# Small products behind the next pair's first filter, in the fourth chunk's bank, and ScalarE's first exp directly behind the flag

## The chip, the cores and the metric

One core of a Trainium2 chip runs the whole program. The metric is device time in microseconds (us). Of the kernel before there are three timed runs, and one more execution that the hardware profiler recorded. TensorE is called PE below, VectorE DVE, ScalarE ACT, GpSimd POOL and SyncE SP, as in the profile.

## The reference

A graph layer of the SchNet kind, for 64 batches of 128 nodes, all in fp32:

```python
h  = relu(layernorm(x))                                   # (64, 128, 128)
g  = exp(coeff * (adj[:, :, :, None] - offsets)**2)        # 64 Gaussians of every distance
f  = softplus(g @ W1.T + b1) - ln2                         # first filter, 128 features
Wf = (f @ W2.T + b2) * adj[..., None] * adj[..., None]     # second filter, masked twice
rf = h @ Wa.T
y  = einsum('bjf,bijf->bif', rf, Wf)                       # sum over the neighbours j
y  = (softplus(y @ Wd1.T + bd1) - ln2) @ Wd2.T + bd2
out = x + y
```

The filters are computed for 64 x 128 x 128 pairs of nodes; everything else is small.

## The kernel before, in words

**Tiling.** A batch (b, 0 to 63) is cut into 8 pairs (p), counted through as g = 8b + p. A pair is 2048 (i, j) couples, held as four chunks (c = 0 to 3) of 512. Two couples share the 128 partitions, 64 Gaussians each, so a filter product uses one half of PE's rows, and products of the two halves run beside each other. fp32 products are two MATMUL records each.

**One pair, engine by engine.** ACT computes the squares of the distances and their Gaussians, for two pairs in one instruction (L514, L519), then exp of z (`exp_z`, L525) and ln (`ln_z`, L533, which writes `h`), one instruction of 128x2048 each per pair. PE computes z of pair g+2 (`filter1`, L607, four products into the four banks of `z_ps`) and the second filter of pair g: for each chunk c a `low(c)` (L611) on the lower rows and a `high(c)` (L617) on the upper rows, both into bank c of `filt_ps`. POOL multiplies the squared distances by `rf` (`factor`, L290, two tiles per pair, a ring of four tiles). DVE multiplies bank c by the factor (`product`, L385), which frees the bank, and sums the product of the chunk before (L393).

**The order on PE in a pair** (`pair`, `begin` and `third`): `low(0)` is issued at the end of the pair before; then `low(1)`, `high(0)`, [in pairs 2 and 5: the slot], `filter1` of g+2, `low(2)`, `high(1)`, `low(3)`, `high(2)`, `low(0)` of g+1, `high(3)`. Each `low(c)` waits until DVE has taken bank c of the pair before (`filt_taken`). `filter1` waits for `z_taken`, which exp of z of pair g+1 sets, and for the Gaussians.

**The slots.** The small products of a batch are done in two places. In pair 2 (`SLOT_FIRST`) PE transposes the normalised x of the next batch (L622) and multiplies the sums of the batch before by Wd1 (`hidden`, L629); in pair 5 (`SLOT_SECOND`) it projects x (`project`, L625) and computes the output (`output`, L633, L634). They use all 128 rows of PE and write `slot_a` and `slot_b`, which lie in bank 2 of `filt_ps`. DVE takes them behind the product of chunk 0 and the sum of chunk 3 of the pair before: L357, L358, L350 in pair 2, L364, L353 in pair 5. `low(2)` of that pair then waits for `slot_done` (L657, L659), since it overwrites the bank. In pair 3 ACT takes exp of the hidden layer (`exp_hidden`, L542, 128x128) behind ln of z of pair 3 and ahead of exp of z of pair 4; it waits for DVE's L358. In pair 4 it takes ln (L546).

**DMA.** SP loads the squared distances, 1 MB per pair, broadcast to 128 partitions (`sq_wide`, L209, a ring of four pairs), each load when POOL has done with that place of the ring, and in pair 2 it stores the next batch's squares (L206). ACT issues the loads of the distances, two of 256 KB per pair (`dist_wide`, L496, a ring of eight pairs).

**The start.** ACT takes the squares and Gaussians of pairs 0 and 1 (L501, L506) and issues 12 loads of distances between and behind them; then the squares of pairs 2 and 3, whose loads SP issues; then it reads a flag (L585) that says whether exp of z can overflow, branches, and takes exp of z of pair 0. With these inputs the safe branch runs.

## Time and profile before

| | |
|---|---|
| median of the three runs | 2967.95 us (2956.71 to 2977.28) |
| the profiled execution: its time, its span | 2972.84 us, 2971.0 us |
| granted TensorE clock, mean | 0.995 |
| busy: PE, DVE, ACT, POOL | 96%, 91%, 97%, 85% of the span |
| moved by DMA | 822.99 MB, mean 277 GB/s |
| chain that ended last, by engine | PE 37%, DMA 25%, POOL 14%, issue 10%, DVE 7%, SP's queue 6% |

In three more stretches of the trace, from one batch's first ln of z to another's:

| batches | from, to (us) | length | POOL waited for loads of `sq_wide` |
|---|---|---|---|
| 14 to 20 | 672.5, 989.4 | 316.90 | 0 |
| 21 to 24 | 989.4, 1170.6 | 181.20 | 17.9 us, 12 times |
| 25 to 27 | 1170.6, 1306.4 | 135.80 | 0 |

The span runs from the first to the last instruction of the one profiled execution; its time is 1.84 us longer. Busy time is a union of instruction times, so an engine at 97% has hardly a free place, but what it waits for in the rest decides where time can be had. The chain goes back from the last instruction to what released it, again and again; "issue" is time in which the engine waited for nothing that the profile shows.

### The profile page before, as it was taken

The page shows a single profiled execution, that of the slowest core. Times are in us where ns is not written, and L with a number is a line of the kernel's source. Part 1 is how long each engine was busy: PE and PEld are TensorE (multiplying, and loading weights), DVE is VectorE, ACT ScalarE, POOL GpSimd, SP SyncE. Part 2 cuts the span into 40 slices and gives each one's busy share as a digit, 9 for nine tenths or more (in the row PEclk, how much of TensorE's full clock was granted, in tenths as well). Part 3 has the DMA queues.
Part 4 walks back from the last instruction along what each step waited for, and adds up shares of the span by engine and source line. Part 5 has one row for each costly group of instructions (what it writes and reads, how often), then busy time and mean ns, then how long its engine had stood idle before and what let it go on. Part 6 is the DMA issues. An engine that isn't in the chain of part 4 may idle for free.

```text
span 2971.0 us, 56288 instructions
## 1 busy us (share of the span) xinstructions
PE 2854.2 (96%) x12873; PEld 1812.0 (61%) x12873; DVE 2703.5 (91%) x4624; ACT 2868.1 (97%) x1669; POOL 2520.1 (85%) x1348
## 2 busy tenths in 40 slices
PE   6999999999999999999999999999999999999998
PEld 3666666666666666665566666666666666666664
DVE  4999999999999999998899999999999999999998
ACT  7999999999999999999899999999999999999996
POOL 4888888888888889888888988888889888889886
PEclk9999999999999999999999999999999999999999
DMA  9999999999999999999999999999999999999992
GB/s 257 276 288 277 285 281 277 299 284 290 290 283 278 270 280 300 290 258 264 267 284 277 285 280 284 284 279 275 280 279 293 295 278 282 294 270 288 292 286 100
DMA packets 192677, 822.99 MB, mean 277 GB/s; under 512 B 28688, under 2 KB 61456, under 8 KB 127120
## 3 DMA queue, kind: packets, MB, share of 16 engines
q1 hardware_dynamic: 111376, 556.35, 61.8%
q10 hardware_dynamic: 81280, 266.40, 35.8%
q8 instruction: 7, 0.11, 0.0%
q14 instruction: 14, 0.11, 0.0%
HBM read 814.25 MB, written 8.39 MB: 277 GB/s over the span
## 4 chain that ended last, share of the span: by engine, by line
PE 37%; DMA 25%; POOL 14%; issue 10%; DVE 7%; SPq 6%; DVEq 1%; POOLq 0%; ACT 0%; ACTq 0%
DMA sq_wide<-squares 22%; PE filt_ps L617 17%; POOL factor L290 12%; PE z_ps L607 11%; PE filt_ps L611 9%; SPq L206 5%; DVE product L385 3%; DMA squares<-adj_sq 3%; DVE yt L393 3%; SPq L209 1%; POOL rstd L274 0%; DMA dist_wide<-distances 0%; DVE zd_low L358 0%; POOL x_bd L263 0%; DVE zd_over L357 0%
## 5 line engine op out<-in xcount | busy, mean ns | idle before, releaser
L290 POOL TENSOR_TENSOR factor<-sq_wide,rft 128x1024 f32<-128x1024 f32 x1024 | 2402.5, 2363 | 426.5 <-DMA sq_wide<-squares 276.4
L611 PE MATMUL filt_ps<-h,weights_sb 64*128 64x512 f32 x4096 | 1871.9, 595 | 82.7 <-DVE xnt L350 57.4
L617 PE MATMUL filt_ps<-h,weights_sb 64*128 64x512 f32 x4096 | 1903.4, 599 | 0.1
L385 DVE SCALAR_TENSOR_TENSOR product<-filt_ps,b_col,factor 128x512 f32<-128x512 f32 x2048 | 1524.9, 745 | 247.0 <-PE filt_ps L617 210.5
L393 DVE TENSOR_REDUCE yt<-product 128x4 f32<-128x512 f32 x2048 | 1385.5, 679 | 2.3 <-issue 2.3
L611 PEld LDWEIGHTS filt_ps<-h,weights_sb 64*128 64x128 f32 x4096 | 747.8, 187 | 597.3 <-issue 374.9
L607 PE MATMUL z_ps<-gauss,weights_sb 64*128 64x512 f32 x4096 | 1098.9, 597 | 12.6 <-ACT soft L525 12.5
L525 ACT ACTIVATE soft<-z_ps,weights_sb 128x2048 f32<-128x2048 f32 x512 | 1004.8, 1962 | 44.7 <-PE z_ps L607 44.1
L533 ACT ACTIVATE h<-soft 128x2048 f32<-128x2048 f32 x512 | 974.5, 1903 | 11.7 <-PE filt_ps L617 11.6
L607 PEld LDWEIGHTS z_ps<-gauss,weights_sb 64*128 64x128 f32 x4096 | 563.7, 187 | 299.2 <-issue 81.4
L617 PEld LDWEIGHTS filt_ps<-h,weights_sb 64*128 64x128 f32 x4096 | 635.1, 185 | 140.7 <-PE filt_ps L611 0.9
L514 ACT ACTIVATE sq<-dist_wide,weights_sb 128x2048 f32<-128x2048 f32 x255 | 509.0, 1996 | 9.6 <-DMA dist_wide<-distances 9.6
L519 ACT ACTIVATE gauss<-sq 128x2048 f32<-128x2048 f32 x255 | 486.3, 1907 | 0.0
L625 PEld LDWEIGHTS filt_ps<-xnt,weights_sb 128*128 128x128 f32 x128 | 19.0, 188 | 48.9 <-DVE product L385 48.0
L542 ACT ACTIVATE soft_d<-zd_low 128x128 f32<-128x128 f32 x65 | 20.0, 308 | 24.9 <-DVE zd_low L358 24.9
L622 PEld LDWEIGHTS filt_ps<-weights_sb,xn 128*128 128x128 f32 x64 | 9.0, 141 | 50.5 <-issue 38.7
L274 POOL TENSOR_TENSOR rstd<-var_eps,power_col 128x1 f32<-128x1 f32 x64 | 35.3, 552 | 2.7 <-DMA weights_sb<-weights 2.7
L625 PE MATMUL filt_ps<-xnt,weights_sb 128*128 128x128 f32 x128 | 31.2, 326 | 0.1
L269 POOL TENSOR_TENSOR adj_sq<-adj_sb 128x128 f32<-128x128 f32 x64 | 25.7, 402 | 5.8 <-DMA adj_sb<-distances 5.8
L629 PE MATMUL filt_ps<-yt,weights_sb 128*128 128x128 f32 x130 | 26.0, 282 | 3.9 <-DVE yt L393 3.9
L263 POOL TENSOR_TENSOR x_bd<-x_sb,weights_sb 128x128 f32<-128x128 f32 x64 | 29.3, 458 | 0.0
L633 PE MATMUL filt_ps<-weights_sb,zd_over 128*128 128x128 f32 x130 | 25.6, 279 | 2.4 <-ACT hd L546 2.4
(40 smaller groups left out, 328.9 us busy)
## 6 DMA issues: line engine op xcount, KB each, us to landing
sq_wide<-squares SPq DMA_DIRECT2D x512, 1024.0 KB, 15.2
dist_wide<-distances ACTq DMA_DIRECT2D x1016, 256.0 KB, 9.0
squares<-adj_sq SPq DMA_DIRECT2D x512, 8.0 KB
x_sb<-x_t SPq DMA_DIRECT2D x64, 64.0 KB, 9.6
adj_sb<-distances SPq DMA_DIRECT2D x64, 64.0 KB, 16.5
out_t<-out_sb SPq DMA_DIRECT2D x64, 64.0 KB, 16.1
dist_wide<-distances SPq DMA_DIRECT2D x8, 256.0 KB, 6.2
weights_sb<-weights SPq DMA_DIRECT2D x1, 545.5 KB, 6.1
```

What stands on the lines that cost most here:

```text
L206: sp.dma_start(to, rows).then_inc(squares_stored, 16)
L290: nc.gpsimd.tensor_tensor(factor[:, n % R_RING, :, :].rearrange("p u (c j) -> p u c j", c=GROUPS), sq_wide[:, p % RING, :, n % 2, :].rearr ...
L385: nc.vector.scalar_tensor_tensor(out=product[:, c, :], in0=filt_ps[:, c, :], scalar=b2_col[:, 0:1], in1=factor[:, n % R_RING, c % 2, :], o ...
L393: nc.vector.tensor_reduce(yt[:, odd, first:first + (GROUPS - 1) * ROWS + 1:ROWS], product[:, c, :].rearrange("p (r j) -> p r j", r=GROUPS) ...
L514: nc.scalar.activation(sq[:, :, :, :], dist_wide[:, d:d + 2, :, :], ACT.Square, bias=offs_col[:, 0:1]).then_inc(sq_done, 1)
L519: nc.scalar.activation(gauss[:, p % 4:p % 4 + 2, :, :], sq[:, :, :, :], ACT.Exp, scale=COEFF).then_inc(gauss_done, 1)
L525: nc.scalar.activation(soft[:, buf, :], z_all, ACT.Exp, bias=b1_col[:, 0:1]).then_inc(z_taken if safe_z else exp_done, 1)
L533: nc.scalar.activation(h[:, buf, :, :].rearrange("p c e -> p (c e)"), soft[:, buf, :], ACT.Ln, bias=0.5, scale=0.5).then_inc(h_done, 1)
L607: return nc.tensor.matmul(z_ps[:, c, :], w1_sb[rows, :], gauss[rows, p % 4, t, :], start=True, stop=True)
L611: return nc.tensor.matmul(filt_ps[:, c, :], w2_sb[0:M, :], h[0:M, buf, c, :], start=True, stop=False).then_inc(half_done, 1)
L617: return nc.tensor.matmul(filt_ps[:, c, :], w2_sb[M:P, :], h[M:P, buf, c, :], start=False, stop=True).then_inc(filt_ready, 1)
L625: nc.tensor.matmul(to, wa_sb[:, :], xnt[:, :], start=True, stop=True).then_inc(slot_ready, 1)
```

## The change

The slot moves on PE from between `high(0)` and `filter1` to behind `filter1`, and its two places move from bank 2 to bank 3 of `filt_ps`. So the wait for `slot_done` moves from `low(2)` to `low(3)` (`third` becomes `fourth`). Ahead of `low(2)` PE now waits, in every pair, until DVE has taken bank 3 of the pair before, where it waited for bank 2; `low(3)` has no such wait any more. At the start ACT reads the flag and takes exp of z of pair 0 first, and then the squares of pairs 2 and 3 and all 12 loads of distances (`second_loads`). DVE's, POOL's and SP's programs stay the same.

```diff
--- before.py
+++ after.py
@@ -115,7 +115,7 @@
         z_ps = ps("z_ps", [P, CHUNKS, HALF])
         filt_ps = ps("filt_ps", [P, CHUNKS, HALF])
         z_all = z_ps[:, :, :].rearrange("p c e -> p (c e)")
-        slot_a, slot_b = filt_ps[:, CHUNKS - 2, 0:P], filt_ps[:, CHUNKS - 2, P:2 * P]
+        slot_a, slot_b = filt_ps[:, CHUNKS - 1, 0:P], filt_ps[:, CHUNKS - 1, P:2 * P]
         first_ps = filt_ps[:, 0, 0:P]
         bound_ps = filt_ps[0:1, 1, 0:P]
         b2_ps = filt_ps[:, 2, 0:P]
@@ -570,27 +570,32 @@
                     if follows(p + 1):
                         exp_z(g + 1, (p + 1) % 2, safe_z)
 
+            def second_loads():
+                squares_of_two(0, 2)
+                for p in range(4, D_RING + 2):
+
+                    if p >= D_RING:
+                        act.wait_ge(sq_done, p - D_RING + 1)
+                    load_dist(p // PAIRS, p % PAIRS)
+
             nc.scalar.preload_act_table_set("natural_log_exp_and_others")
             act.wait_ge(cleared, 4)
             act.wait_ge(weights_in, WEIGHTS)
             for p in range(2):
                 first_square(p)
                 first_gaussians(p)
-                act.wait_ge(sq_done, p + 1)
-                load_dist(0, p + RING)
-            for p in range(RING + 2, D_RING + 2):
-                load_dist(p // PAIRS, p % PAIRS)
-            squares_of_two(0, 2)
             act.wait_ge(flag_set, 1)
             safe = act.value_load(z_safe[0:1, 0:1], min_val=0, max_val=1)
             with act.If(safe > 0):
                 exp_z(0, 0, True)
+                second_loads()
                 with act.Fori(0, B - 2) as b:
                     batch(b, None, True)
                 batch(B - 2, PAIRS, True)
                 batch(B - 1, 0, True)
             with act.Else():
                 exp_z(0, 0, False)
+                second_loads()
                 with act.Fori(0, B - 2) as b:
                     batch(b, None, False)
                 batch(B - 2, PAIRS, False)
@@ -650,14 +655,13 @@
                 pe.wait_ge(filt_taken, TAKEN_CREDIT - 3 + CHUNKS * g)
                 low(buf, 0)
 
-            def third(b, p, g, last):
-
-                pe.wait_ge(filt_taken, TAKEN_CREDIT - 1 + CHUNKS * g)
+            def fourth(b, p, g, last):
+
                 if p == SLOT_FIRST:
                     pe.wait_ge(slot_done, slots_before(b) + 2 - last)
                 if p == SLOT_SECOND:
                     pe.wait_ge(slot_done, slots_before(b) + 4 - 2 * last)
-                low(p % 2, 2)
+                low(p % 2, 3)
 
             def pair(b, odd, p, last):
 
@@ -669,10 +673,6 @@
                 pe.wait_ge(filt_taken, TAKEN_CREDIT - 2 + CHUNKS * g)
                 low(buf, 1)
                 high(buf, 0, halves + 1)
-                if p in (SLOT_FIRST, SLOT_SECOND):
-
-                    pe.wait_ge(filt_taken, TAKEN_CREDIT - 1 + CHUNKS * g)
-                    slot(b, odd, p, last)
                 if more:
 
                     pe.wait_ge(z_taken, g + 2)
@@ -681,10 +681,13 @@
                     filter1(ahead, 1)
                     filter1(ahead, 2).then_inc(z_ready, 1)
                     filter1(ahead, 3).then_inc(z_ready, 1)
-                third(b, p, g, last)
+                pe.wait_ge(filt_taken, TAKEN_CREDIT + CHUNKS * g)
+                if p in (SLOT_FIRST, SLOT_SECOND):
+
+                    slot(b, odd, p, last)
+                low(buf, 2)
                 high(buf, 1, halves + 2)
-                pe.wait_ge(filt_taken, TAKEN_CREDIT + CHUNKS * g)
-                low(buf, 3)
+                fourth(b, p, g, last)
                 high(buf, 2, halves + 3)
                 if not last or p + 1 < PAIRS:
                     begin(g + 1, 1 - buf)
```

On PE, pair 2 of a batch (`SLOT_FIRST`). Before, from the end of `high(0)` to `low(2)`; `xn` marks the transpose and `yt` the hidden layer's product:

```order
L617 MATMUL filt_ps<-h,weights_sb 128x512 [waits half_done]
L674 REGISTER_ALU
L621 REGISTER_ALU [waits filt_taken]
L622 MATMUL filt_ps<-weights_sb,xn 128x128 [waits xn_done]
L628 ISA
L629 MATMUL filt_ps<-yt,weights_sb 128x128 [waits summed]
L678 REGISTER_ALU
L679 REGISTER_ALU [waits z_taken]
L607 MATMUL z_ps<-gauss,weights_sb 128x512 [waits gauss_done]
L607 MATMUL z_ps<-gauss,weights_sb 128x512 x3
L657 REGISTER_ALU [waits filt_taken]
L611 MATMUL filt_ps<-h,weights_sb 128x512 [waits slot_done]
```

After, from `filter1` to `low(3)`:

```order
L612 MATMUL z_ps<-gauss,weights_sb 128x512 x3
L684 REGISTER_ALU
L626 REGISTER_ALU [waits filt_taken]
L627 MATMUL filt_ps<-weights_sb,xn 128x128 [waits xn_done]
L633 ISA
L634 MATMUL filt_ps<-yt,weights_sb 128x128 [waits summed]
L616 MATMUL filt_ps<-h,weights_sb 128x512
L621 REGISTER_ALU
L622 MATMUL filt_ps<-h,weights_sb 128x512 [waits half_done]
L661 REGISTER_ALU
L616 MATMUL filt_ps<-h,weights_sb 128x512 [waits slot_done]
```

The two small products stand behind `filter1` (L612), `low(2)` follows them without a wait for the slot, and the wait stands at `low(3)`. Pair 5 changes in the same way.

On PE, an ordinary pair, the two `low` behind `filter1`. Before:

```order
L607 MATMUL z_ps<-gauss,weights_sb 128x512 x3
L655 REGISTER_ALU
L611 MATMUL filt_ps<-h,weights_sb 128x512 [waits filt_taken]
L616 REGISTER_ALU
L617 MATMUL filt_ps<-h,weights_sb 128x512 [waits half_done]
L686 REGISTER_ALU
L611 MATMUL filt_ps<-h,weights_sb 128x512 [waits filt_taken]
```

After:

```order
L612 MATMUL z_ps<-gauss,weights_sb 128x512 x3
L684 REGISTER_ALU
L616 MATMUL filt_ps<-h,weights_sb 128x512 [waits filt_taken]
L621 REGISTER_ALU
L622 MATMUL filt_ps<-h,weights_sb 128x512 [waits half_done]
L616 MATMUL filt_ps<-h,weights_sb 128x512
```

One wait is left of two, and it asks for the later of the two banks.

On ACT, the start of the program, up to the first instruction of the loop. Before:

```order
L506 ACTIVATE gauss<-sq 128x1024
L496 DMA dist_wide<-distances 64x1024 x2
L501 ACTIVATE sq<-dist_wide,weights_sb 128x1024
L506 ACTIVATE gauss<-sq 128x1024
L496 DMA dist_wide<-distances 64x1024 x10
L514 ACTIVATE sq<-dist_wide,weights_sb 128x2048
L585 TENSOR_LOAD z_safe
L585 ISA x2
L586 COMPARE_AND_BRANCH
L525 ACTIVATE soft<-z_ps,weights_sb 128x2048
```

After:

```order
L506 ACTIVATE gauss<-sq 128x1024
L501 ACTIVATE sq<-dist_wide,weights_sb 128x1024
L506 ACTIVATE gauss<-sq 128x1024
L588 TENSOR_LOAD z_safe
L588 ISA x2
L589 COMPARE_AND_BRANCH
L525 ACTIVATE soft<-z_ps,weights_sb 128x2048
L514 ACTIVATE sq<-dist_wide,weights_sb 128x2048
L496 DMA dist_wide<-distances 64x1024 x12
```

The exp of z (L525) stands ahead of the squares (L514), and all 12 loads stand behind them.

## Rows read from the trace of the kernel before

**Rows 1.** Waits, whole span: engine, line, what for; us in total, times, longest.

```profile
PE filt_ps L611 <- DVE xnt L350: 57.4, 63, 1.4
...
ACT soft L525 <- PE z_ps L607: 44.1, 134, 1.5
```

**Rows 2.** Timeline, ACT, pairs 3 and 5 of batch 15: start, us; idle before in brackets.

```profile
734.31 1.91 ACT L533 ACTIVATE h<-soft 128x2048 f32<-128x2048 f32 x1
736.11 0.31 ACT L542 ACTIVATE soft_d<-zd_low 128x128 f32<-128x128 f32 x1
...
751.27 1.91 ACT L533 ACTIVATE h<-soft 128x2048 f32<-128x2048 f32 x1
753.46 1.97 ACT L525 ACTIVATE soft<-z_ps,weights_sb 128x2048 f32<-128x2048 f32 x1 [0.29 <-PE z_ps L607]
```

**Rows 3.** Timeline, PE, pairs 1 and 2 of batch 15.

```profile
727.33 2.20 PE L607 MATMUL z_ps<-gauss,weights_sb 64*128 64x512 f32 x8
729.04 0.59 PE L611 MATMUL filt_ps<-h,weights_sb 64*128 64x512 f32 x1
...
732.52 0.59 PE L617 MATMUL filt_ps<-h,weights_sb 64*128 64x512 f32 x1
733.04 0.33 PE L622 MATMUL filt_ps<-weights_sb,xn 128*128 128x128 f32 x1
733.21 0.39 PE L629 MATMUL filt_ps<-yt,weights_sb 128*128 128x128 f32 x2
733.52 1.99 PE L607 MATMUL z_ps<-gauss,weights_sb 64*128 64x512 f32 x8
736.28 0.69 PE L611 MATMUL filt_ps<-h,weights_sb 64*128 64x512 f32 x1 [0.78 <-DVE xnt L350]
```

**Rows 4.** Timeline, DVE, the same two pairs: chunk 3 of pair 0, the slot of pair 2.

```profile
727.78 0.74 DVE L385 SCALAR_TENSOR_TENSOR product<-filt_ps,b_col,factor 128x512 f32<-128x512 f32 x1
...
735.43 0.34 DVE L357 TENSOR_SCALAR zd_over<-filt_ps,bd_over 128x128 f32<-128x128 f32 x1
735.69 0.34 DVE L358 TENSOR_SCALAR zd_low<-filt_ps,weights_sb 128x128 f32<-128x128 f32 x1
```

**Rows 5.** Timeline, PE, pair 5 of batch 15.

```profile
750.01 0.59 PE L617 MATMUL filt_ps<-h,weights_sb 64*128 64x512 f32 x1
...
751.08 0.39 PE L634 MATMUL filt_ps<-weights_sb,hd 128*128 128x128 f32 x2
751.40 1.99 PE L607 MATMUL z_ps<-gauss,weights_sb 64*128 64x512 f32 x8
753.61 0.69 PE L611 MATMUL filt_ps<-h,weights_sb 64*128 64x512 f32 x1 [0.23 <-DVE rft L353]
```

**Rows 6.** Timeline, DVE, the slot of the same pair 5.

```profile
753.08 0.28 DVE L364 TENSOR_TENSOR out_sb<-filt_ps,x_bd 128x128 f32<-128x128 f32 x1
```

**Rows 7.** Waits of POOL in batches 0 to 13 (29.2 to 672.5 us).

```profile
POOL factor L290 <- DMA sq_wide<-squares: 102.3, 45, 18.0
```

**Rows 8.** Waits of POOL in batches 28 to 49 (1306.4 to 2320.3 us).

```profile
POOL factor L290 <- DMA sq_wide<-squares: 135.6, 74, 5.2
```

**Rows 9.** Windows, batches 0-13, 28-49, 50-61: engines' busy us, PEclk, DMA share, GB/s.

```profile
29.20:672.50 643.30, 622.59 (x2806) 393.10 (x2803) 584.30 (x998) 627.35 (x366) 551.70 (x295) 1.00 1.00 284
...
1306.40:2320.30 1013.90, 980.74 (x4424) 623.36 (x4422) 928.44 (x1585) 985.57 (x573) 864.92 (x463) 1.00 1.00 279
2320.30:2863.70 543.40, 531.33 (x2415) 339.70 (x2413) 505.77 (x865) 536.68 (x314) 473.10 (x253) 1.00 1.00 285
```

**Rows 10.** Timeline, ACT and its queue, the start: loads, squares 2 and 3, first ln.

```profile
13.03 6.98 ACTq L496 DMA_DIRECT2D dist_wide<-distances  x10
23.67 2.00 ACT L514 ACTIVATE sq<-dist_wide,weights_sb 128x2048 f32<-128x2048 f32 x1 [9.59 <-DMA dist_wide<-distances]
...
29.23 1.90 ACT L533 ACTIVATE h<-soft 128x2048 f32<-128x2048 f32 x1
```

**Rows 11.** Groups of instructions, 2889 to 2907 us (batch 62, pair 5).

```profile
L611 PE MATMUL filt_ps<-h,weights_sb 64*128 64x512 f32 x21 | 11.2, 675 | 2.7 <-DVE rft L353 2.7
```

## The prediction

> **What bounds the kernel now.** I read the page first: ACT is busy 97% of the span, PE 96%, and the chain that ended last runs through both PE and DMA. So the question is what ACT and PE wait for in the few per cent that are left. The waits say it [rows 1]. PE waits for DVE's L350, the last slot instruction of pair 2, 63 times, 57.4 us; for L353 in pair 5 it waits too, 0.23 us in the batch below [rows 5]. ACT waits for z 134 times, 44.1 us, about twice a batch.
>
> Then the timeline of one undisturbed batch, number 15. ACT starts ln of pair 3 at 734.31 and the next instruction at 736.11, 1.80 us later; that is its pace without a wait. In pair 5 ln starts at 751.27 and exp of z only at 753.46, 2.19 us later [rows 2]: 0.39 us are lost there, of which the row shows 0.29 as idle. The same happens once more a batch (134 waits of 0.33 us in the mean [rows 1]); I count 0.36 for it. Both are z products that PE delivers late, behind the slots. ACT so loses 0.75 us per batch. The 12 batches 50 to 61 take 543.4 us [rows 9], 45.28 us each; at ACT's own pace a batch would take 45.28 - 0.75 = 44.53 us.
>
> Last, who else holds the pace. POOL waits for the loads of `sq_wide`: 102.3 us in batches 0 to 13, 135.6 us in batches 28 to 49 [rows 7, 8]. In these 36 batches the 16 DMA engines are busy with a share of 1.00 and move 284 and 279 GB/s, and a batch takes 643.3 / 14 = 45.95 and 1013.9 / 22 = 46.09 us [rows 9]. There the transfers set the pace as much as the engines do. In batches 14 to 20, 25 to 27 and 50 to 61 (22 in all) POOL is ahead, and the period stays at 45.3 (316.90 / 7, 135.80 / 3). Four more (21 to 24) are between the two; I count them with the tight ones, which makes 40. Batches 62 and 63 are outside the loops.
>
> **Pair 2, on PE.** Before, the last record of `high(0)` starts at 732.52; a product on half the rows would follow 0.11 later (my reading of the dense stretches), at 732.63. The transpose uses all rows and starts at 733.04, so 0.41 goes to draining the array; `filter1` starts at 733.52 [rows 3], so the slot costs 0.89 us of PE. `low(2)` follows `filter1` after 729.04 - 727.33 = 1.71 us where nothing holds it. It would be due at 735.23, and starts at 736.28, since DVE frees the bank so late. Loss 1.05 us.
>
> After, `filter1` starts at 732.64 (the exp of z of pair 3, which sets `z_taken`, stands two instructions ahead of the ln at 734.31 [rows 2], and with some 1.85 us for the one between them it is over by about 732.5: just in time). No row shows a slot behind `filter1`. Its price lies between 0.48 (no drain) and twice the drain, 1.30; I take 0.89, since `filter1` runs on the same half rows as `high(0)`. Slot from 734.76, `low(2)` at 732.64 + 1.71 + 0.89 = 735.24, `low(3)` due 0.86 later, 736.10. DVE reaches the slot at 735.43 [rows 4] by its own chain, which does not move. The slot's last product ends 0.56 behind its start (733.21 + 0.39 - 733.04), at 735.32: 0.11 us before DVE asks. So DVE is not held up, frees the slot as before, and `low(3)` starts at 736.28 where it started at 736.28 + 0.97 = 737.25. **PE gains 0.97 us.**
>
> **Pair 5.** The same working [rows 5]: `filter1` would be due at 750.12, was at 751.40, so the slot costs 1.28 us. After: `filter1` 750.12, `low(2)` 753.11, `low(3)` 753.97. The products end 0.94 behind the slot's start at 752.24, at 753.18; DVE was ready at 753.08 [rows 6], so it waits 0.1, frees the bank by 753.75, and nothing waits. Before, `low(3)` came at 753.61 + 0.97 = 754.58. **PE gains 0.6 us.** And z of pair 7 is ready at 750.12 + 2.20 = 752.32, before ACT wants it at 751.27 + 1.80 = 753.07.
>
> **Sum per batch.** PE's round gets 1.57 us shorter, ACT has only 0.75 us to give. So ACT's pace, 44.53 us, becomes the bound, and PE has 0.8 us to spare. Gain 0.75 us per batch where nothing else holds.
>
> **The wait of every pair.** `low(2)` now needs bank 3 of the pair before. In the ordinary pair DVE takes it by 727.78 + 0.74 = 728.52 [rows 4] and `low(2)` is due at 729.04 [rows 3]: cover 0.52 us, cost nothing. If DVE is late by more than that (POOL behind its loads), PE is held 0.86 us earlier than before; DVE's own next chunk is not, since it has three products to do first. I cost it at 0 to 0.3 us in each of the 40 tight batches and take 0.
>
> **The loads.** A gain of 0.75 us per batch needs the DMAs to bring the same bytes in 1.7% less time. In 22 batches POOL is ahead and I count all: 22 x 0.75 = 16.5 us. In the 40 tight batches the bound below is 0, above 40 x 0.75 = 30. They lie in three stretches; in each the loads set the total, and what PE's change can save is the lead that POOL builds up (two tiles of the ring, by POOL's 473.1 / 12 / 16 = 2.46 us each [rows 9] some 5 us), spent once per stretch: 0 to 13 us. I take 8. The Trainium skill ("DMA: Bandwidth & Descriptors", Specifications) gives an HBM limit of about 358 GB/s per core. By that page, as an estimate, the 12.9 MB of a batch need 36 us and would never hold anything back. The rows say 279 to 285 GB/s with the engines' share at 1.00, so I go by the rows and keep the page's case as a rival.
>
> **The last batches.** In batch 62 PE waits 2.7 us for L353, and its matmuls then take 675 ns in the mean, not 595 [rows 11]. After the change PE goes on by one more `low`, so its wait is 0.86 us shorter. I take 2 us, bounds 0 to 4.
>
> **The start.** Before, the squares of pairs 2 and 3 wait for their loads until 23.67, and the first ln starts at 29.23. Ten loads take ACT's queue 6.98 us [rows 10], so 12 take 8.4. After, exp of z of pair 0 is done early, and the squares' loads compete with fewer others: they may land 3 to 4 us sooner, near 20. But then the 12 loads are issued ahead of the Gaussians of pairs 2 and 3: 20 + 8.4 = 28.4, ln at 30.2. If they land later, it is later. Bounds -1 to +4, taken as 0.
>
> **Total.** 16.5 + 8 + 2 + 0 = 26.5 us off the profiled execution: span 2944.5, time 2946.3. The median of the runs lies 4.9 us below the profiled time, within their scatter of 20 us; I forecast 2944 for the median.
>
> **Rivals.** (1) The loads never bind at the shorter period (the page's case): 62 x 0.75 + 2 = 48.5 us, about 2921. For it: POOL's lead returns fully within a few batches. Against it: 238 us of waits in 36 batches. (2) The loads bind everywhere: the free batches turn tight, and only the lead is saved: 0 to 13 us, 2960 to 2968. For it: the share is 1.00 in batches 50 to 61 too. (3) Slower: ACT's small exp (L542) follows ln of pair 3 at 736.11 and needs DVE's L358, done at 735.69 + 0.34 = 736.03 [rows 2, 4]. Cover 0.08 us, plus 0.11 at PE. If a slot behind `filter1` costs x more than I took, ACT stands still for x - 0.19 in every batch. At x = 0.94 the gain is gone; slower by 1% (30 us) needs x = 1.4, beyond my upper bound for the drain, 0.41 more. At that upper bound: 63 x 0.2 = 14 us given back, 2958. A late start adds up to 4 us. (4) The order changes nothing because PE meets its wait at `low(3)`: excluded by the working unless DVE is later than the rows show.
>
> **Chances.** My case (20 to 35 us off) 0.45; rival 1 0.22; rival 2, or 3 in part, 0.26; slower than before by any amount 0.07. The range 2918 to 2966 holds all but the slower case and the edge of rival 1 and 2. About 1% is what a measurement of this kernel can tell from no change; 1% off is 2938. Rival 1 and a third of my case lie below it: faster 0.38, same 0.58, slower 0.04.
>
> **What would show it.** Right: free batches of 44.5 us; ACT's wait for z near zero; PE's waits for L350 at `low(3)`, short, and hardly any for L353; POOL waiting longer for `sq_wide`. Wrong: waits of L542 for L358 in most batches; DVE's L357 waiting for PE's small products by more than 0.2 us; PE waiting at `low(2)` in ordinary pairs; free batches still at 45.28; a first ln later than 32 us.

## The result, and the profile after

| | before | after |
|---|---|---|
| median of the runs | 2967.01 us (2956.71 to 2977.28, 4 runs) | 2933.37 us (2924.09 to 2939.21, 4 runs) |
| profiled execution: time, span | 2972.84, 2971.0 us | 2939.21, 2937.1 us |

The ratio is 0.9884, 95% interval 0.984 to 0.9927: 1.2% faster, by both traces 33.9 us of span. The forecast was 2944 for the median and 26.5 us off the span. Here and below, a ratio leaves out executions over 1.5% above the fastest of the same kernel (one of e0's, 2967.41 us, and one of e3's); the medians have them.

The page of the changed kernel; PE and ACT are busy with 98% and 97%:

```profile
span 2937.1 us, 55788 instructions
...
PE 2871.1 (98%) x12873; PEld 1858.7 (63%) x12873; DVE 2711.2 (92%) x4624; ACT 2852.0 (97%) x1669; POOL 2515.9 (86%) x1348
...
PE 33%; DMA 32%; POOL 17%; issue 8%; SPq 7%; DVE 2%; POOLq 0%; DVEq 0%; ACT 0%
```

The bytes are those of before, 822.99 MB. The last line is the chain by engine: DMA has 32% of it now (25% before), PE 33% (37%).

The waits over the whole span (us in total, times, longest). PE's lines have moved: `low` is L616 now, `high` L622, `filter1` L612, the small products L627 to L639.

```profile
POOL factor L290 <- DMA sq_wide<-squares: 327.3, 190, 10.7
ACT soft_d L542 <- DVE zd_low L358: 26.3, 20, 12.9
ACT soft L525 <- PE z_ps L612: 23.5, 25, 2.9
PE filt_ps L616 <- DVE product L385: 19.4, 26, 2.1
PE filt_ps L616 <- DVE rft L353: 8.3, 11, 1.2
PE filt_ps L616 <- DVE xnt L350: 6.9, 18, 1.0
```

PE's wait for L350 was 57.4 us in 63 batches and ACT's for z 44.1 us in 134 [rows 1]; 6.9 and 23.5 are left. POOL's wait for the loads of `sq_wide` is the largest; in the whole trace of before it was 276.4 us, 142 times.

A batch of the new kernel that nothing holds up is number 25. Timeline of ACT (start, duration), from its first ln of z to the next batch's; the rows left out are of the same pace:

```profile
1171.32 1.94 ACT L533 ACTIVATE h<-soft 128x2048 f32<-128x2048 f32 x1
...
1187.86 1.95 ACT L533 ACTIVATE h<-soft 128x2048 f32<-128x2048 f32 x1
1189.66 0.35 ACT L542 ACTIVATE soft_d<-zd_low 128x128 f32<-128x128 f32 x1
...
1195.32 0.34 ACT L546 ACTIVATE hd<-soft_d 128x128 f32<-128x128 f32 x1
1195.52 2.00 ACT L525 ACTIVATE soft<-z_ps,weights_sb 128x2048 f32<-128x2048 f32 x1
...
1204.71 1.95 ACT L533 ACTIVATE h<-soft 128x2048 f32<-128x2048 f32 x1
1206.51 2.01 ACT L525 ACTIVATE soft<-z_ps,weights_sb 128x2048 f32<-128x2048 f32 x1
...
1215.70 1.96 ACT L533 ACTIVATE h<-soft 128x2048 f32<-128x2048 f32 x1
```

The batch takes 1215.70 - 1171.32 = 44.38 us (45.28 before), and no row of ACT in it shows a wait. Pair 5's exp of z starts 1.80 behind its ln, where it was 2.19 [rows 2].

The same batch on PE, the slots of pair 2 and pair 5:

```profile
1186.25 2.16 PE L612 MATMUL z_ps<-gauss,weights_sb 64*128 64x512 f32 x8
1188.34 0.33 PE L627 MATMUL filt_ps<-weights_sb,xn 128*128 128x128 f32 x1
...
1188.82 0.69 PE L616 MATMUL filt_ps<-h,weights_sb 64*128 64x512 f32 x1
...
1189.87 0.69 PE L616 MATMUL filt_ps<-h,weights_sb 64*128 64x512 f32 x1
...
1203.15 2.20 PE L612 MATMUL z_ps<-gauss,weights_sb 64*128 64x512 f32 x8
...
1206.14 0.69 PE L616 MATMUL filt_ps<-h,weights_sb 64*128 64x512 f32 x1
```

Counted from `filter1`, the slot of pair 2 starts at 2.09 and `low(2)` at 2.57; the prediction had 2.12 and 2.60. `low(3)` follows at 1189.87. In pair 5 `low(2)` starts at 2.99, as forecast. DVE's small instructions in pair 2, in the same batch:

```profile
1189.27 0.34 DVE L358 TENSOR_SCALAR zd_low<-filt_ps,weights_sb 128x128 f32<-128x128 f32 x1
1189.53 0.28 DVE L350 TENSOR_SCALAR xnt<-filt_ps 128x128 f32<-128x128 f32 x1
```

L358 ends at 1189.61, 0.05 us before ACT's L542 starts. L350 ends at 1189.81 and `low(3)` starts 0.06 later. At 0.97 us behind `low(2)`, as in pair 5 of this batch (1206.14 and 1207.11), PE would have come to it at 1189.79: DVE now frees the bank just when PE needs it.

**Where the 33.9 us are.** Both spans can be cut by the starts of ln of z (L533): up to the first one, the 63 batches, and the last one. From the 63 batches I take out their free period, the one that most of the undisturbed batches share. What is left over is the time that batches were late.

| | first ln | 63 x free period | late | last batch | span |
|---|---|---|---|---|---|
| before | 29.2 | 63 x 45.28 = 2852.6 | 31.3 | 58.0 | 2971 |
| after | 28.8 | 63 x 44.37 = 2795.3 | 56.4 | 56.5 | 2937 |

The engines' round gave 57.3 us. 25.1 of them came back as lateness. Before, 44 of the 63 batches ran at the free period, now 34. The windows of batches 0 to 7 and of 8 to 14 show the two kinds (engines' busy us, PEclk, DMA share, GB/s):

```profile
28.80:412.60 383.80, 365.35 (x1595) 227.38 (x1597) 332.46 (x566) 357.82 (x209) 306.47 (x164) 0.98 1.01 271
412.60:723.30 310.70, 310.70 (x1410) 205.18 (x1408) 296.04 (x505) 310.70 (x184) 273.31 (x148) 1.00 0.99 288
```

Batches 0 to 7 take 47.98 us each, with the DMA engines' share at 1.01. Batches 8 to 14 take 44.39, with PE and ACT busy in all of the 310.70 us, and the share is 0.99.

### The profile page after: what moved, and what is told of

Read it like the earlier page. It is cut to its first block, busy times and chain, and to the rows that moved or that the text cites. A ratio compares the mean times of both kernels' runs of the same rounds, so it can differ in the third digit from the quotient of the medians.

```text
span 2937.1 us, 55788 instructions
## 1 busy us (share of the span) xinstructions
PE 2871.1 (98%) x12873; PEld 1858.7 (63%) x12873; DVE 2711.2 (92%) x4624; ACT 2852.0 (97%) x1669; POOL 2515.9 (86%) x1348
## 2 busy tenths in 40 slices
DMA packets 192677, 822.99 MB, mean 280 GB/s; under 512 B 28688, under 2 KB 61456, under 8 KB 127120
## 4 chain that ended last, share of the span: by engine, by line
PE 33%; DMA 32%; POOL 17%; issue 8%; SPq 7%; DVE 2%; POOLq 0%; DVEq 0%; ACT 0%
DMA sq_wide<-squares 27%; POOL factor L290 15%; PE filt_ps L622 14%; PE z_ps L612 10%; PE filt_ps L616 9%; SPq L206 7%; DMA squares<-adj_sq 5%; DVE product L385 1%; POOL rstd L274 1%; SPq L209 1%; POOL x_bd L263 1%; POOL xc L275 0%; POOL adj_sq L269 0%; DVE yt L393 0%; PE filt_ps L630 0%
## 5 line engine op out<-in xcount | busy, mean ns | idle before, releaser
L290 POOL TENSOR_TENSOR factor<-sq_wide,rft 128x1024 f32<-128x1024 f32 x1024 | 2398.8, 2364 | 397.1 <-DMA sq_wide<-squares 327.3
L616 PE MATMUL filt_ps<-h,weights_sb 64*128 64x512 f32 x4096 | 1910.2, 599 | 45.5 <-DVE product L385 19.4
L622 PE MATMUL filt_ps<-h,weights_sb 64*128 64x512 f32 x4096 | 1953.3, 606 | 0.0
L612 PE MATMUL z_ps<-gauss,weights_sb 64*128 64x512 f32 x4096 | 1122.6, 595 | 1.9 <-ACT soft L525 1.9
L616 PEld LDWEIGHTS filt_ps<-h,weights_sb 64*128 64x128 f32 x4096 | 728.3, 186 | 565.3 <-issue 326.3
L525 ACT ACTIVATE soft<-z_ps,weights_sb 128x2048 f32<-128x2048 f32 x512 | 1028.0, 2008 | 23.5 <-PE z_ps L612 23.5
L533 ACT ACTIVATE h<-soft 128x2048 f32<-128x2048 f32 x512 | 1000.7, 1955 | 12.4 <-PE filt_ps L622 12.3
L612 PEld LDWEIGHTS z_ps<-gauss,weights_sb 64*128 64x128 f32 x4096 | 626.0, 187 | 277.1 <-ACT soft L525 49.4
L622 PEld LDWEIGHTS filt_ps<-h,weights_sb 64*128 64x128 f32 x4096 | 632.4, 185 | 117.2 <-PE filt_ps L616 0.6
L514 ACT ACTIVATE sq<-dist_wide,weights_sb 128x2048 f32<-128x2048 f32 x255 | 522.8, 2050 | 5.3 <-DMA dist_wide<-distances 5.3
L519 ACT ACTIVATE gauss<-sq 128x2048 f32<-128x2048 f32 x255 | 498.3, 1954 | 5.9 <-issue 5.9
L630 PEld LDWEIGHTS filt_ps<-xnt,weights_sb 128*128 128x128 f32 x128 | 19.0, 188 | 48.9 <-DVE product L385 28.8
L542 ACT ACTIVATE soft_d<-zd_low 128x128 f32<-128x128 f32 x65 | 22.8, 350 | 26.4 <-DVE zd_low L358 26.3
L364 DVE TENSOR_TENSOR out_sb<-filt_ps,x_bd 128x128 f32<-128x128 f32 x65 | 18.8, 290 | 28.4 <-PE filt_ps L639 28.4
L627 PEld LDWEIGHTS filt_ps<-weights_sb,xn 128*128 128x128 f32 x64 | 8.9, 140 | 48.7 <-issue 48.7
L630 PE MATMUL filt_ps<-xnt,weights_sb 128*128 128x128 f32 x128 | 31.3, 326 | 0.0
## 6 DMA issues: line engine op xcount, KB each, us to landing
sq_wide<-squares SPq DMA_DIRECT2D x512, 1024.0 KB, 15.5
```

What stands on the lines that cost most here:

```text
L290: nc.gpsimd.tensor_tensor(factor[:, n % R_RING, :, :].rearrange("p u (c j) -> p u c j", c=GROUPS), sq_wide[:, p % RING, :, n % 2, :].rearr ...
L514: nc.scalar.activation(sq[:, :, :, :], dist_wide[:, d:d + 2, :, :], ACT.Square, bias=offs_col[:, 0:1]).then_inc(sq_done, 1)
L519: nc.scalar.activation(gauss[:, p % 4:p % 4 + 2, :, :], sq[:, :, :, :], ACT.Exp, scale=COEFF).then_inc(gauss_done, 1)
L525: nc.scalar.activation(soft[:, buf, :], z_all, ACT.Exp, bias=b1_col[:, 0:1]).then_inc(z_taken if safe_z else exp_done, 1)
L533: nc.scalar.activation(h[:, buf, :, :].rearrange("p c e -> p (c e)"), soft[:, buf, :], ACT.Ln, bias=0.5, scale=0.5).then_inc(h_done, 1)
L612: return nc.tensor.matmul(z_ps[:, c, :], w1_sb[rows, :], gauss[rows, p % 4, t, :], start=True, stop=True)
```

## The experiments

Ratios are to the kernel before, measured beside the experiment, with the 95% interval; times are medians. The kernel before had 2960.54 us beside e0 to e3, 2962.18 beside e4 to e7 and 2958.66 beside e8 to e11, so between these groups the ratios are what can be compared.

### The two parts apart

`e0_after` is the changed kernel once more.

> The changed kernel again, as the measure beside the three that follow. Both theories: about 2933 us (2924 to 2940), batches not held by loads at 44.37 us from ln to ln, first ln of batch 8 near 412 us where the kernel before had it at 400.

2935.17 us, 0.9882 (0.9847 to 0.9916): the result repeats. The executions that count in the ratio are wide apart, five from 2911.04 to 2941.69 us; those of the kernel before beside it, 23 in number, lie between 2953.0 and 2973.5.

`e1_slot_only` has the slot's move and bank, and ACT's start as before (the diff's first, third and later pieces). `e2_start_only` has the start alone (the second piece, `second_loads`).

> Only the slot moves; ACT's start is that of the kernel before. Theory A (the slot gives the whole gain, and the new start costs time by its late loads of distances): 2915 to 2930 us, below the changed kernel, batch 8 begins by 395 us, free batches at 44.37. Theory B (the new start is part of the gain): 2940 or more.

> Only ACT's start changes; the slot stays as before. Theory A: free batches at 45.28 us, and 2967 to 2980 us, equal to the kernel before or up to 12 us slower. Theory B: faster than before, 2960 or less.

e1: 2926.57 us, 0.9875 (0.9855 to 0.9894). e2: 2965.0 us, 1.0005 (0.999 to 1.002). The whole gain is the slot's; the start is worth nothing that these runs can tell. e1's total fits theory A, and e2's is 2 us below A's range. But A's own claim, that the new start costs time, is not shown: the ratios of e1 and e0 agree within their intervals, and batch 8 of e1 begins at 403.5 us, not by the 395 expected (412.6 in the changed kernel). The start does have an effect within its first 40 us. ACT and its queue at the start of the changed kernel:

```profile
19.08 2.00 ACT L514 ACTIVATE sq<-dist_wide,weights_sb 128x2048 f32<-128x2048 f32 x1 [2.07 <-DMA dist_wide<-distances]
19.10 7.67 ACTq L496 DMA_DIRECT2D dist_wide<-distances  x12
26.97 1.91 ACT L519 ACTIVATE gauss<-sq 128x2048 f32<-128x2048 f32 x1 [5.89 <-issue]
...
35.75 2.00 ACT L514 ACTIVATE sq<-dist_wide,weights_sb 128x2048 f32<-128x2048 f32 x1 [3.21 <-DMA dist_wide<-distances]
37.65 1.89 ACT L533 ACTIVATE h<-soft 128x2048 f32<-128x2048 f32 x1
```

The squares of pairs 2 and 3 start at 19.08 in place of 23.67 [rows 10], but the Gaussians behind them wait 5.89 us for ACT's own queue to issue 12 loads. Those loads come later than before, so the squares of pairs 4 and 5 wait 3.21 us for them at 35.75. ln of pair 1 starts at 37.65 (35.29 before), though ln of pair 0, at 28.79, is 0.44 earlier.

`e10_start_mix` issues the loads of pairs 4 and 5 early, as before, and the other eight behind the squares.

```diff
             def second_loads():
                 squares_of_two(0, 2)
-                for p in range(4, D_RING + 2):
+                for p in range(6, D_RING + 2):
...
                 first_gaussians(p)
+                load_dist(0, p + RING)
```

> The changed kernel, with the loads of pairs 4 and 5 issued where they were before and only eight behind the squares. Theory (at the new start ACT is held by 12 issues in a row and then by the loads of pairs 4 and 5, 3.21 us): the Gaussians of pairs 2 and 3 start some 2 to 3 us earlier than 26.97, the first ln before 27.5, and ln of pair 1 below 35.5 where it was at 37.65. No change of the total that one run can tell.

```profile
22.92 2.00 ACT L514 ACTIVATE sq<-dist_wide,weights_sb 128x2048 f32<-128x2048 f32 x1 [5.91 <-DMA dist_wide<-distances]
22.93 5.01 ACTq L496 DMA_DIRECT2D dist_wide<-distances  x8
...
35.49 1.90 ACT L533 ACTIVATE h<-soft 128x2048 f32<-128x2048 f32 x1
```

ln of pair 1 comes at 35.49, as expected. The rest was not: ln of pair 0 does not come earlier (29.95, where I had expected less than 27.5), and the Gaussians of pairs 2 and 3 start at 28.13, not 2 to 3 us ahead of 26.97. With four more loads under way, the squares again wait for theirs until 22.92. The one run took 2927.06 us, within the scatter of the changed kernel. So the two starts trade one late load for another.

### Bank and place apart

`e6_bank_only` puts the small products into bank 3 and makes `low(3)` wait for `slot_done`, but leaves them ahead of `filter1`. `e7_place_only` puts them behind `filter1`, in bank 2. Both start as before. Against before, the core of e6, and then what e7 adds (the same lines go from ahead of `filter1`):

```diff
-        slot_a, slot_b = filt_ps[:, CHUNKS - 2, 0:P], filt_ps[:, CHUNKS - 2, P:2 * P]
+        slot_a, slot_b = filt_ps[:, CHUNKS - 1, 0:P], filt_ps[:, CHUNKS - 1, P:2 * P]
...
-                low(p % 2, 2)
+                low(p % 2, 3)
...
-                    pe.wait_ge(filt_taken, TAKEN_CREDIT - 1 + CHUNKS * g)
+                    pe.wait_ge(filt_taken, TAKEN_CREDIT + CHUNKS * g)
                     slot(b, odd, p, last)
```

```diff
                     filter1(ahead, 3).then_inc(z_ready, 1)
+                if p in (SLOT_FIRST, SLOT_SECOND):
+
+                    pe.wait_ge(filt_taken, TAKEN_CREDIT - 1 + CHUNKS * g)
+                    slot(b, odd, p, last)
                 third(b, p, g, last)
```

> Half of the slot's move: its results go to bank 3 and the wait to low(3), but the slot stays ahead of filter1 (ACT's start as before). PE then waits for bank 3 of the pair before ahead of filter1. Theory (what counts is that low(2) and high(1) cover DVE's slot): PE gains 0.86 us in pair 2 and 0.5 in pair 5, less the wait ahead of filter1 (DVE takes bank 3 at 733.67 where the slot began at 733.04: up to 0.6 us in pair 2), z of pair 7 is late by some 0.4 us as before; batch 44.5 to 44.9 us, 2935 to 2950. Rival (place alone counts): 45.3 us, 2960 or more.

> The other half: the slot stands behind filter1, but stays in bank 2, so low(2) waits for slot_done (ACT's start as before). Theory: DVE asks for the slot at the same time, low(2) starts where it did before, PE's round is no shorter in pair 2, and in pair 5 low(2) comes 0.1 later; z of pairs 7 is early but PE's own round stays at 45.2 to 45.4 us; 2955 to 2975. Rival (what counts is z in time for ACT): 44.4 to 44.6 us, 2925 to 2940.

e6: 2965.85 us, 1.0016 (1.0001 to 1.0031). I had expected a shorter batch of 44.5 to 44.9 us; it is 45.38. PE in pair 5 of batch 20, where the slot stands ahead of `filter1`, and ACT behind it:

```profile
983.66 0.49 PE L625 MATMUL filt_ps<-xnt,weights_sb 128*128 128x128 f32 x2 [0.77 <-DVE product L385]
...
984.52 1.99 PE L607 MATMUL z_ps<-gauss,weights_sb 64*128 64x512 f32 x8
```

```profile
983.79 1.92 ACT L533 ACTIVATE h<-soft 128x2048 f32<-128x2048 f32 x1
986.59 1.97 ACT L525 ACTIVATE soft<-z_ps,weights_sb 128x2048 f32<-128x2048 f32 x1 [0.87 <-PE z_ps L607]
```

The wait for L350 is gone, but the slot now waits 0.77 us for bank 3, which DVE gives back one chunk later than bank 2, and `filter1` stands behind it. So z is late, and exp of z starts 2.80 us behind its ln in place of 1.80: ACT loses 1.00 us in this one place (0.87 of it marked as idle), where before it lost 0.39 and 0.36 in two and 0.10 in a third. In the whole of e6 it waits for z 63.3 us, 70 times.

e7: 2979.91 us, 1.0076 (1.0049 to 1.0103), slower than before, and 5 us above the expected 2955 to 2975. Its free batches take 45.52 and 45.60 us in turn. Pair 2 of batch 20:

```profile
970.37 2.16 PE L607 MATMUL z_ps<-gauss,weights_sb 64*128 64x512 f32 x8
972.46 0.33 PE L622 MATMUL filt_ps<-weights_sb,xn 128*128 128x128 f32 x1
...
973.99 0.69 PE L611 MATMUL filt_ps<-h,weights_sb 64*128 64x512 f32 x1 [0.98 <-DVE xnt L350]
```

z comes in time, but `low(2)` stands directly behind the slot and waits 0.98 us for DVE, where in the changed kernel `low(2)` and `high(1)` fill that time. **Neither half gives anything alone. The gain needs `filter1` ahead of the slot and another chunk's work between the slot and the `low` that overwrites its bank.**

### The earlier wait of every pair

`e3_two_waits`: in pairs without a slot, `low(2)` waits for bank 2 and `low(3)` for bank 3 again.

```diff
-                pe.wait_ge(filt_taken, TAKEN_CREDIT + CHUNKS * g)
                 if p in (SLOT_FIRST, SLOT_SECOND):
+                    pe.wait_ge(filt_taken, TAKEN_CREDIT + CHUNKS * g)
                     slot(b, odd, p, last)
+                else:
+                    pe.wait_ge(filt_taken, TAKEN_CREDIT - 1 + CHUNKS * g)
                 low(buf, 2)
                 high(buf, 1, halves + 2)
+                if p not in (SLOT_FIRST, SLOT_SECOND):
+                    pe.wait_ge(filt_taken, TAKEN_CREDIT + CHUNKS * g)
```

> The changed kernel, but in the six ordinary pairs of a batch low(2) waits for bank 2 and low(3) for bank 3, as before. Prediction's theory (the earlier wait for bank 3 costs 0, since DVE has three products to do first): within 5 us of the changed kernel. Rival (with POOL late in most batches the earlier wait holds PE back): 5 to 12 us faster, fewer PE waits for DVE's products (19.4 us in the changed kernel).

2940.48 us, 0.9911 (0.9892 to 0.993), no faster than the changed kernel (e0: 0.9882, and the intervals overlap). So the early wait has no cost that these runs can tell. That is so with the late batches counted: their lateness, cut as in the table above, is 59.5 us here and 56.4 in the changed kernel.

### Engines without the loads

`e4_before_quarter` and `e5_after_quarter` are before and the changed kernel with a quarter of the bytes in each load of `sq_wide` behind the first four. They leave three of the four rows of each load out; POOL works on what stood there, so their output is not the program's.

```diff
-                sp.dma_start(sq_wide[:, p % RING, :, :, :],
-                             squares[b, p, :, :, :].partition_broadcast(P)).then_inc(sq_in[p % RING], 16)
+                    sp.dma_start(sq_wide[:, p % RING, 0, 0, :],
+                                 squares[b, p, 0, 0, :].partition_broadcast(P)).then_inc(sq_in[p % RING], 16)
```

> The kernel before, but behind the first four every load of squared distances brings only the first of its four rows of 512, a quarter of the bytes (POOL works on what was loaded first for the rest). If the engines alone set 45.28 us per batch and the loads add the rest: no batch over 45.4 in the loop, the last two as before, about 2940 us, PE still waiting some 78 us for the slots. If the loads were no part of the time: 2967.

> The changed kernel with the same quarter loads. Theory (loads take back part of the gain): every batch at 44.37 us, 28.8 + 62 x 44.37 + some 102 for the last = 2882, so 55 to 60 us faster than the kernel before with quarter loads. Rival (something else takes the gain back, as PE waiting for bank 3 or the small exp): 2905 or more.

e4: 2945.01 us, 0.9951 (0.9935 to 0.9967). e5: 2889.10 us, 0.9762 (0.9743 to 0.9781), its four executions within 0.2 us. The engines alone gain 55.9 us, 55 to 60 as expected (both totals lie 5 to 7 us above what I had written). By the ratios the full loads cost the kernel before 1 - 0.9951 = 0.5%, 15 us, and the changed kernel 0.9882 - 0.9762 = 1.2%, 36 us; by the spans of the traces it is 2971.0 - 2946.2 = 25 and 2937.1 - 2887.1 = 50. Either way the cost rises, by 21 or by 25 us. POOL, which stood 327.3 us for its loads in 190 waits, now waits for DVE, and for loads only once (12.2 us):

```profile
POOL factor L294 <- DVE product L389: 285.5, 326, 7.1
```

### The stores of the squares

In the windows above the DMA engines are as busy in the free batches (0.99) as in the late ones (1.01), but move 288 GB/s in the one and 271 in the other. That does not look like one fixed limit of the transfers. SP's queue shows something else. One of the longest such stretches in the changed kernel, batch 21, pair 2:

```profile
1005.77 0.33 SPq L209 DMA_DIRECT2D sq_wide<-squares  x1
1006.20 10.58 SPq L206 DMA_DIRECT2D squares<-adj_sq  x8
1016.99 11.04 SPq L209 DMA_DIRECT2D sq_wide<-squares  x4
```

SP issues eight stores of 8 KB in 10.58 us, and the loads of `sq_wide` that come due in that time, one each 5.5 us or so, stand behind them. POOL then waits 2.96 us for a load, until 1018.20. Batch 21 itself still takes 44.39 us, so this wait is not yet lateness. Over the 63 such groups of the trace the eight stores take 6.4 to 14.4 us, 8.0 in the median. A single store takes 0.62 us to issue in the median, and the longest 5.63; a single load 0.33, and the longest 7.01. `e8_split_stores` is e1 with two stores in each of the pairs 0 to 3, behind the load of that pair; `e9_before_split` is before with the same edit.

```diff
-                    if p == 2 and not last:
-                        store_squares(b + 1)
                     ahead = p + RING
...
                         load_squares(b + ahead // PAIRS, ahead % PAIRS)
+                    if p < QUARTERS and not last:
+                        store_squares(b + 1, [p])
```

> The slot's move alone (ACT's start as before), and SP stores the next batch's squares two DMAs at a time in pairs 0 to 3, each behind the load of that pair, where all eight stood in pair 2 ahead of a load. Theory (what takes back part of the gain is not the bytes alone but SP's stretch of stores and its wait for them, some 6 us per batch in which no squared distances are asked for): POOL's wait for loads falls from 317 us to under 150, more batches at 44.37, 2895 to 2915 us. Rival (the bytes alone hold it back): 2920 to 2935, as the slot's move alone.

> The kernel before with the same split stores. Theory: its engines hold 45.28 us per batch, so only its late batches gain, some 30 us in all at most: 2938 to 2950 us, near the 2945 of the kernel before with quarter loads. Rival: 2955 to 2970.

e8: **2901.02 us, 0.9805 (0.9774 to 0.9836), faster than both kernels**; the interval lies below those of the changed kernel and of e1. e9: 2952.66 us, 0.9969 (0.9951 to 0.9987), just above the 2938 to 2950 that I had expected. From e8, POOL's wait and SP's queue:

```profile
POOL factor L290 <- DMA sq_wide<-squares: 159.4, 117, 17.0
```

```profile
1022.95 0.34 SPq L209 DMA_DIRECT2D sq_wide<-squares  x1
1023.66 1.50 SPq L206 DMA_DIRECT2D squares<-adj_sq  x2
```

POOL's wait halves (e1: 316.9 us, 176 times), 54 of 63 batches run at 44.40 us, and lateness is 11.6 us (e1: 48.7). Two stores take 1.5 us in the median, no load takes more than 1.45 us to issue (e1: 5.24), and of the chain that ended last SP's L206 has 0% (e1: 7%). The issues of L206 and L209 together, behind the start, take SP 500 us in e8 and 789 in e1, 4.6 us less per batch. The total and POOL's wait are near what I had expected (2895 to 2915 us, under 150 us), but the part on SP's own wait was wrong. Ahead of the next batch's first load SP waits for the stores to land, and that rose:

```profile
SPq L219 <- DMA squares<-adj_sq: 688.2, 60, 18.4
```

In e1 it was 376.7 us. So that wait is not what made the loads late; what is left is the stretch of eight issues, eight writes at once, or their place ahead of that pair's load and not behind it. No run sets these apart, and none shows why a few issues take so much longer than the rest. The kernel before gains little from the same edit, since its engines hold it at 45.27 us anyway.

### How little cover ACT's small exp has

`e11_longer_slot` is e5 with `hidden` computed four times, so that the slot of pair 2 is three products longer.

```diff
+                    pe.wait_ge(summed, SUM_CREDIT + CHUNKS * PAIRS * b)
+                    for _ in range(3):
+                        nc.tensor.matmul(slot_b, wd1_sb[:, :], yt[:, 1 - odd, :], start=True, stop=True)
                     hidden(1 - odd, CHUNKS * PAIRS * b)
```

> The changed kernel with quarter loads (so that no load disturbs), and the hidden layer's product of pair 2 done four times in place of once, 0.22 us each by the profile, 0.66 us more. Rival 3 of the prediction (ACT's small exp has a cover of 0.19 us): ACT stands still for 0.47 us in each of 63 batches, 2889 + 30 = 2919 us, the idle time before L546's neighbour, the exp of the hidden layer, at some 13 + 30 us. If PE's and DVE's cover is larger than I read: 2889 to 2895.

2923.46 us, 34.4 us more than e5, 0.55 a batch. One batch on PE, then on ACT, and the waits:

```profile
1217.90 0.83 PE L651 MATMUL filt_ps<-yt,weights_sb 128*128 128x128 f32 x6
1218.57 0.39 PE L638 MATMUL filt_ps<-yt,weights_sb 128*128 128x128 f32 x2
```

```profile
1217.28 1.93 ACT L537 ACTIVATE h<-soft 128x2048 f32<-128x2048 f32 x1
1219.64 0.31 ACT L546 ACTIVATE soft_d<-zd_low 128x128 f32<-128x128 f32 x1 [0.43 <-DVE zd_low L362]
```

```profile
ACT soft_d L546 <- DVE zd_low L362: 40.4, 65, 13.0
```

The slot is 1218.57 - 1217.90 = 0.67 us longer, and L546 (the L542 of the others) starts 2.36 behind its ln in place of 1.80, 0.56 late. What is lost in between, 0.11 us, is all the cover that there is in this batch; I had expected 0.19, and 2919 us. What goes beyond it is paid in full, in each batch: 0.56 of the 0.67 us here, and 34.4 / 63 = 0.55 by the total.

## Why the prediction was right, and where it was not

**What bounds the kernel** was read right. Both waits that it named went down with the slot's move (e1: 7.8 us for L350 and 18.8 for z), ACT has no wait left in the batch that nothing holds, and with a quarter of the loads before and after differ by the engines' 55.9 us alone (e4, e5).

**The slots on PE.** The price behind `filter1` was taken as 0.89 us in pair 2 and 1.28 in pair 5; `low(2)` came at 2.57 and 2.99 behind `filter1`, forecast 2.60 and 2.99. That PE would reach `low(3)` with DVE just done is what batch 25 shows.

**The gain of a batch was sized too small**: 0.91 us, not the 0.75 of the prediction's "I count 0.36 for it" and "ACT so loses 0.75". Its view was the list of waits, 134 of them, about two in a batch. Batch 15 holds a third loss that no row marks as one. Before, on ACT:

```profile
741.76 0.31 ACT L546 ACTIVATE hd<-soft_d 128x128 f32<-128x128 f32 x1
742.06 1.97 ACT L525 ACTIVATE soft<-z_ps,weights_sb 128x2048 f32<-128x2048 f32 x1
```

Exp of z starts 0.30 us behind L546, because its `filter1` on PE runs from 739.82 to 742.02; in the changed kernel it starts 0.20 behind (1195.32 to 1195.52). That is 0.10. A further 0.02 is in each of the three exps of z that were late: the next instruction starts 1.87 us behind it, where it is 1.85 without a wait. With the 0.39 and 0.36 these make the 0.91. Over 62 batches 0.16 us make 9.9.

**The loads.** The prediction gave 24.5 of 46.5 us to the batches and so 22 back to the loads. Without batch 62 the lateness rose by 27.9 us (27.2 to 55.1) in this pair of traces, and by e4 and e5 the loads' cost rose by 21 to 25. The size was near. The picture behind the size was only half right, so that it came near is in part luck. The prediction split the batches into 22 where the whole gain counts and 40 where "the loads set the total". By e8 the loads had room at the shorter period: 54 batches run at 44.40 us with the same bytes. What held them was for the most part the way that the stores of the squares are issued: the ratio goes from 0.9875 (e1) to 0.9805 (e8), 21 us, and to 0.9762 (e5) another 13. That was in the trace of before too (e9 takes its lateness from 31.3 to 8.9 us).

**The wait of every pair** at nothing: no run contradicts it (e3). **The last batches**: 2 us were taken. Batch 62 took 49.39 us before, 4.1 above the free period, and 45.65 after, 1.3 above: 2.8 us. In its pair 5 (2855 to 2875 us) PE waits less for L353 than the 2.7 of [rows 11]:

```profile
PE filt_ps L616 <- DVE rft L353: 1.1, 1, 1.1
```

**The start** at nothing: right as a sum (e2), and the first ln at 28.79 where 30.2 was worked out, as the squares started a microsecond before the forecast 20 and the 12 loads took 7.67 us where 8.4 was taken. That pairs 4 and 5 would then wait for their loads was not seen; a late start was looked for only up to the first ln.

**The sum**: forecast 26.5, measured 33.9. It differs by 9.9 (engines), -5.9 (loads), 2.3 (batch 62 and the last batch: 2.8 + 1.5 against 2) and 0.4 (start), with 0.9 for batch 62's own share of the shorter round. That is 7.6; the sum of the measured terms is 34.1, 0.2 above the spans' difference, by rounding. Two misses cancel in part: a batch's gain was taken too small, and so was what the loads take back. The 2944 itself lies between the 2946.3 of the sum and the 2946.3 - 4.9 = 2941.4 that the prediction's own offset gives; it gives no working for the choice.

**The rivals.** (1), loads that never bind: it did not come, but e8, without the eight stores in a row, comes near its case. The Trainium skill ("DMA: Bandwidth & Descriptors", Issuing engines are not separate DMA queues) says that to issue from several engines saves only the sequencer's time, which is usually small beside the transfer. For the loads of the changed kernel that holds: 0.33 us to issue in the median, and 15.5 to landing. But the eight small stores hold the same queue for 8.0 us in the median, 10.58 in the stretch shown, and that is not small beside the 15.5 of the loads behind them. (2), loads that bind everywhere: fell, with 34 batches at 44.37. (3), ACT's small exp late: a real mechanism, with less cover than was read for it (0.11 us by e11, not 0.19), and not reached, as the slot behind `filter1` costs no more than ahead of it. The 26.3 us of that wait in the changed kernel are 20 waits, of which one of 12.9 is the longest. (4), no change of order: fell.

## What to carry to other kernels

Work that another engine must consume before a buffer is free wants two places at once: behind the work that a third engine waits for, and with independent work between it and what overwrites the buffer; e6 and e7 show that neither alone gives anything. When a wait is to be priced, compare the times from start to start along the whole batch, not only the rows that are marked as waits. When a faster round runs into its loads, look at what the issuing queue does ahead of a late load before taking the transfer rate as the limit: two stores at a time, behind that pair's load, in place of eight ahead of it gave back most of it.

## What the runs showed of the hardware that was not expected

- **A DMA share of 1.00 did not stand for one rate.** The changed kernel moves 284 GB/s with a share of 0.99, e8 289 with 1.00, each from its first ln to near the end of the loops, and the first eight batches of the changed kernel 271 at 1.01.

- **An issue can take many times its usual time.** In the changed kernel a store takes 0.62 us to issue in the median and 5.63 at most, a load of 1 MB 0.33 and 7.01; in e8, with the stores two at a time, 1.58 and 1.45 at most. With quarter loads (e5) the longest are 0.74 and 0.39.
- **Loads issued from ACT's queue hold up ACT**: 12 of 256 KB took 7.67 us, and the Gaussians behind them stood 5.89.
- **The scatter of the changed kernel went with the loads**: 15 us over its four executions and 31 over the five of e0 that count in its ratio, 0.2 over four with a quarter of the bytes. In the kernel before it was 21 us, and with a quarter of the bytes still 5.
